# Four samples per Gram matmul, and shorter rings, in a DLRM tower

### Which function is being tuned?

```python
e = stack([tbl_f[ids[:, f]] for f in range(26)], axis=1)        # 2048 x 26 x 128
sd = einsum('bfd,bd->bf', e, dense_features)                    # 26 products
ss = einsum('bfd,bgd->bfg', e, e)
pairs = ss[:, iu, ju]                                           # 325 products, iu < ju
h = concatenate([dense_features, sd, pairs, dense_features], axis=1)
h = maximum(h @ W_top1 + b_top1, 0)                             # 607 -> 512
h = maximum(h @ W_top2 + b_top2, 0)                             # 512 -> 256
y = h @ W_top3                                                  # 256 -> 1
```

### What was edited?

The vectors of a sample now take 32 columns in `vecT` instead of 27 (the five more are zero), so that the columns of four neighbouring samples form a 128x128 operand, which is multiplied with itself. Of each 128x128 product the four 32x32 blocks on the diagonal are wanted. Four such products fill a bank, and the Gram uses four banks in turn (the two row banks and the two lookup banks). ScalarE copies blocks 0 and 1 of a bank, VectorE blocks 2 and 3, each with a copy of 32x104. VectorE turns and spreads a tile between the drains of the next, and sets two of the next quad's one-hot packs during the drains of the first tile, two more after the last. The one-hot ring has four buffers instead of six, the row ring five instead of six. The last layer is turned round (one weight column against 256 samples), its results lie on one partition, and they are stored in two transfers. The samples of a tile are ordered differently by the host's layout of the ids.

```diff
-    RING = 6
+    RING = 4
-    ROWS_RING = 6
+    ROWS_RING = 5
-    HALF = 16
+    GROUP = 4
+    RUNS = P // GROUP
+    SHARE = 4
+    GU = RUNS // SHARE
...
-    ROWS_AFTER_GRAM = {0: [15], 1: [16, 17]}
-    TURN_AFTER = {RING - 1: [0, 1, 2], RING + 1: [3]}
+    ROWS_AFTER_GRAM = {1: [15, 16, 17]}
+    TURN_AFTER_DRAIN, COPY_AFTER_DRAIN = 2, 5
+    PACKS_AHEAD = {2: 0, 5: 1}
...
-        vecT = sb("vecT", [P, QS, VECS])
+        vecT = sb("vecT", [P, QS, BL])
...
+        gram_bank = vec_bank + sum_bank
...
-            sp.dma_start(y.rearrange("(p t) o -> p (t o)", t=TILES), y_cols[:]).then_inc(y_stored, 16)
+            for h in range(2):
+                sp.dma_start(y.rearrange("(p h t) o -> h p (t o)", p=P, h=2)[h:h + 1],
+                             y_half[h].rearrange("o (p t) -> o p t", p=P)).then_inc(y_stored, 16)
...
+            nc.vector.memset(vecT[:, :, VECS:BL], 0.0)
...
+            def drain_gram(q, t):                                  # VectorE
+                tile = TQ * q + t
+                if tile >= 2:
+                    dve.wait_ge(tile_turned, tile - 1)
+                for k in range(GU):
+                    use = gram_at(q, t, k)
+                    dve.wait_ge(gram_filled, use + 1)
+                    for j in range(2, GROUP):
+                        last = nc.vector.tensor_copy(
+                            dots[BL * j:BL * (j + 1), tile % 2, SHARE * k:SHARE * (k + 1), :],
+                            gram_bank[use % 4][BL * j:BL * (j + 1), :].rearrange("c (g n) -> c g n", g=SHARE)[
+                                :, :, BL * j + 1:BL * j + VECS])
+                    last.then_inc(gram_high, 1)
+                    if t == 0 and k in PACKS_AHEAD and q + 1 < QUADS:
+                        set_pack(q + 1, PACKS_AHEAD[k])
+                    if t and k == TURN_AFTER_DRAIN:
+                        turn(tile - 1)
+                    if t and k == COPY_AFTER_DRAIN:
+                        spread_pairs(tile - 1)
...
-            for q in range(1, QUADS):
-                for p in range(PACKS):
-                    set_pack(q, p)
-                    for t in TURN_AFTER.get(p, []):
-                        turn(q - 1, t)
-            for t in range(TQ):
-                turn(QUADS - 1, t)
+            for q in range(QUADS):
+                if q:
+                    for p in range(RING, PACKS):
+                        set_pack(q, p)
+                for t in range(TQ):
+                    drain_gram(q, t)
+                if q + 1 < QUADS:
+                    for p in range(len(PACKS_AHEAD), RING):
+                        set_pack(q + 1, p)
+                turn(TQ * q + TQ - 1)
+                spread_pairs(TQ * q + TQ - 1)
...
-            def drain_gram(q, t, h):
-                tile, use = TQ * q + t, gram_at(q, t, h)
...
-                nc.scalar.copy(dots[:, tile % 2, h * HALF:(h + 1) * HALF, :],
-                               vec_bank[use % 2][:, 0:HALF * GC].rearrange("p (i f) -> p i f", f=GC)
-                               ).then_inc(vec_drained, 1)
+            def drain_gram(q, t):                                  # ScalarE
...
+                for k in range(GU):
+                    use = gram_at(q, t, k)
+                    act.wait_ge(gram_filled, use + 1)
+                    for j in range(2):
+                        last = nc.scalar.copy(
+                            dots[BL * j:BL * (j + 1), tile % 2, SHARE * k:SHARE * (k + 1), :],
+                            gram_bank[use % 4][BL * j:BL * (j + 1), :].rearrange("c (g n) -> c g n", g=SHARE)[
+                                :, :, BL * j + 1:BL * j + VECS])
+                    last.then_inc(gram_low, 1)
...
-            def gram(q, t, h):
-                into = gram_at(q, t, h)
-                free_vec(into)
-                for i in range(HALF):
-                    for j in range(4):
-                        s = t * P + BL * j + h * HALF + i
-                        last = nc.tensor.matmul(vec_bank[into % 2][BL * j:BL * j + GC, i * GC:(i + 1) * GC],
-                                                vecT[:, s, 0:GC], vecT[:, s, 1:VECS], start=True, stop=True)
-                last.then_inc(vec_filled, 1)
+            def gram(q, t):
+                for k in range(GU):
+                    use = gram_at(q, t, k)
+                    if use >= 4:
+                        free_gram(use)
+                    for g in range(SHARE):
+                        s0 = t * P + (SHARE * k + g) * GROUP
+                        four = vecT[:, s0:s0 + GROUP, :].rearrange("d s v -> d (s v)")
+                        last = nc.tensor.matmul(gram_bank[use % 4][:, g * P:(g + 1) * P], four, four,
+                                                start=True, stop=True)
+                    last.then_inc(gram_filled, 1)
...
-                for t in range(TD):
-                    for b in range(M2):
-                        last = nc.tensor.matmul(work_bank[use % 2][:, t:t + 1], h2[:, b, t * P:(t + 1) * P],
-                                                w3_sb[:, b:b + 1], start=(b == 0), stop=(b == M2 - 1))
+                for b in range(M2):
+                    last = nc.tensor.matmul(work_bank[use % 2][0:1, 0:DS], w3_sb[:, b:b + 1], h2[:, b, :],
+                                            start=(b == 0), stop=(b == M2 - 1))
```

More of the change, by code:

```diff
@@ L66, in build, with gram_at @@
     PAIRS_AFTER = {14: 2, 15: 3}
[L68 to L74, removed]
+    VEC_USES = 2 * GROUPS
+    def gram_at(q, t, k):
+        return GU * (TQ * q + t) + k
     def place(v):
@@ L81, in pairs_of @@
         return slice(end - 1, end - 1 - n if end > n else None, -1)
-    ids_v = ids.rearrange("(p t) f -> p t f", t=TILES)
     ctx = ExitStack()
@@ L98, in build @@
         xT = sb("xT", [P, 2, QS])
-        vecT = sb("vecT", [P, QS, VECS])
+        vecT = sb("vecT", [P, QS, BL])
         parts = sb("parts", [RP, PARTS, sum(CH), DIM], fp32r)
         onehot = sb("onehot", [RP, RING, PW, QS], fp32r)
-        idsT = sb("idsT", [NH, BATCH], fp16)
-        ids_i = vecT[0:NH, :, :].rearrange("n s v -> n (s v)")[:, 0:BATCH].bitcast(i32)
-        y_cols = sb("y_cols", [P, TILES])
+        lines = sb("lines", [65, BATCH], fp16)
+        idsT = lines[0:NH, :]
+        y_half = [lines[32 * (h + 1):32 * (h + 1) + 1, :].bitcast(fp32) for h in range(2)]
         pick = sb("pick", [NH, NH, P], fp16)
@@ L128, in build @@
         w_all = sb("w_all", [P, weights.shape[1] - HID1])
+        ids_i = w_all[0:NH, 0:BATCH].bitcast(i32)
         w1x = w_all[:, 0:HID1]
@@ L155, in build @@
         vec_filled, vec_drained = sem("vec_filled"), sem("vec_drained")
+        gram_filled, gram_low, gram_high = sem("gram_filled"), sem("gram_low"), sem("gram_high")
         work_filled, work_drained = sem("work_filled"), sem("work_drained")
@@ L167, in _ @@
         def _(sp):
-            sp.dma_start(ids_all[:], ids_v).then_inc(ids_loaded, 16)
+            sp.dma_start(ids_all[:], ids).then_inc(ids_loaded, 16)
             sp.dma_start(ids_i, ids_t).then_inc(ids_t_loaded, 16)
@@ L189, in _ @@
                 load_raw(n)
+            sp.wait_ge(ids_cast, 1)
             sp.dma_start(w_all[:], weights[:, HID1:]).then_inc(weights_loaded, 16)
@@ L196, in _ @@
             sp.wait_ge(work_drained, NW * DUOS)
-            sp.dma_start(y.rearrange("(p t) o -> p (t o)", t=TILES), y_cols[:]).then_inc(y_stored, 16)
-            sp.wait_ge(y_stored, 16)
+            for h in range(2):
+                sp.dma_start(y.rearrange("(p h t) o -> h p (t o)", p=P, h=2)[h:h + 1],
+                             y_half[h].rearrange("o (p t) -> o p t", p=P)).then_inc(y_stored, 16)
+            sp.wait_ge(y_stored, 32)
         @block.gpsimd
@@ L215, in _ @@
                 if g >= ROWS_RING:
-                    freed = g - ROWS_RING
-                    pool.wait_ge(vec_filled, rows_at(freed // (2 * GROUPS), freed % (2 * GROUPS)) + 1)
+                    pool.wait_ge(vec_filled, g - ROWS_RING + 1)
                 for n in range(FG):
@@ L257, in set_pack, with turn @@
                     ALU.is_equal).then_inc(pack_set, 1)
-            def turn(q, t):
-                tile = TQ * q + t
-                dve.wait_ge(vec_drained, gram_at(q, t, 1) + 1)
+            def turn(tile):
+                dve.wait_ge(gram_low, GU * (tile + 1))
+                dve.wait_ge(gram_high, GU * (tile + 1))
                 if tile:
@@ L265, in turn, with spread_pairs @@
                                     dots[:, tile % 2, :, :].rearrange("p i c -> p c i")).then_inc(tile_turned, 1)
+            def spread_pairs(tile):
                 if tile >= 2:
@@ L301, in copy_x @@
                 if q:
[L302 to L305, removed]
+                    act.wait_ge(gram_filled, GU * TQ * q)
+                nc.scalar.copy(vecT[:, :, place(0)].rearrange("d (t i j) -> d t j i", t=TQ, j=GROUP),
+                               xT[:, q % 2, :].rearrange("d (t j i) -> d t j i", t=TQ, j=GROUP)
```

(67 more changed lines are left out.)

### Where does the old version spend its time?

How to read it: one execution, slowest core, us unless ns; L and a number is a source line. 1 busy time by engine, 2 the same in 40 slices (tenths; PEclk the granted TensorE clock), 3 DMA queues, 4 the chain that set the end, 5 groups by cost and what they waited for, 6 DMA issues and landing times.

```text
span 550.1 us, 12229 instructions
## 1 busy us (share of the span) xinstructions
PE 371.7 (68%) x5424; PEld 292.8 (53%) x5424; DVE 231.8 (42%) x579; ACT 174.8 (32%) x221; POOL 277.8 (50%) x297
## 2 busy tenths in 40 slices
PE   2640767426369859945579849964469859975697
PEld 0420545315357747834367637843357648864576
DVE  5710759333135545532235545352226535404500
ACT  1400445122133324521233325341224325442122
POOL 7777466753507656664507656673506656600000
PEclk9885686856669869986569969977669978995699
DMA  8521262210102111211102111211101111100000
GB/s 198 144 53 52 69 204 66 63 44 23 41 4 54 44 38 47 64 43 42 36 8 54 43 39 43 70 45 30 37 15 45 43 45 42 48 13 4 4 0 2
DMA packets 11596, 26.94 MB, mean 49 GB/s; under 512 B 5032, under 2 KB 5160, under 8 KB 11408
## 3 DMA queue, kind: packets, MB, share of 16 engines
q0 software_dynamic: 9216, 18.89, 13.2%
q1 hardware_dynamic: 2328, 7.27, 4.8%
HBM read 26.14 MB, written 0.01 MB: 48 GB/s over the span
## 4 chain that ended last, share of the span: by engine, by line
PE 56%; issue 21%; another core or an unknown queue 9%; ACT 9%; POOL 4%; DVE 1%; DMA 1%
PE sum_bank L410 18%; PE vec_bank L436 12%; PE work_bank L462 8%; PE vec_bank L426 5%; PE work_bank L472 5%; ACT vecT L316 4%; POOL rows L221 4%; PE work_bank L458 3%; ACT vecT L310 3%; PE work_bank L450 2%; PE work_bank L481 2%; PE id_bank L396 1%; ACT late L342 1%; DVE onehot L253 1%
## 5 line engine op out<-in xcount | busy, mean ns | idle before, releaser
L221 POOL DMA_INDIRECT rows<-in_tbl,ids_all x288 | 275.0, 955 | 204.1 <-PE vec_bank L426 82.6
L253 DVE TENSOR_TENSOR onehot<-id_bank,row_f 125x1024 fp32r<-125x1024 f32 x128 | 152.3, 1221 | 171.6 <-PE sum_bank L410 65.2
L410 PE MATMUL sum_bank<-onehot,parts 125*128 125x512 f32 x512 | 166.2, 459 | 5.8 <-DVE onehot L253 3.5
L436 PE MATMUL vec_bank<-vecT 128*26 128x26 f32 x4096 | 67.9, 215 | 96.3 <-issue 71.1
L410 PEld LDWEIGHTS sum_bank<-onehot,parts 125*128 125x128 f32 x512 | 103.4, 214 | 32.5 <-issue 13.9
L436 PEld LDWEIGHTS vec_bank<-vecT 128*26 128x26 f32 x4096 | 56.5, 131 | 109.8 <-issue 80.9
L316 ACT COPY vecT<-vec_bank 128x512 f32<-128x512 f32 x72 | 85.7, 1206 | 74.6 <-remote 47.8
L264 DVE STREAM_TRANSPOSE late<-late 128x832 f32<-128x832 f32 x16 | 28.6, 1786 | 110.8 <-ACT late L325 110.8
L426 PE MATMUL vec_bank<-ident,rows 128*128 128x128 f32 x288 | 50.4, 305 | 10.0 <-issue 5.0
L325 ACT COPY late<-vec_bank 128x416 f32<-128x416 f32 x32 | 16.2, 507 | 120.9 <-PE vec_bank L436 120.9
L310 ACT COPY vecT<-sum_bank 128x512 f32<-128x512 f32 x32 | 39.0, 1220 | 44.2 <-remote 22.7
(11 more groups left out here) (23 smaller groups left out, 101.4 us busy)
## 6 DMA issues: line engine op xcount, KB each, us to landing
rows<-in_tbl,ids_all POOLq DMA_INDIRECT x288
late<-in_tbl SPq DMA_DIRECT2D x8, 480.0 KB
w_all<-in_weights SPq DMA_DIRECT2D x1, 1540.0 KB
xT<-in_dense_t SPq DMA_DIRECT2D x4, 256.0 KB
late<-in_weights SPq DMA_DIRECT2D x1, 256.0 KB
ids_all<-in_ids SPq DMA_DIRECT2D x1, 208.0 KB, 2.9
late<-in_tbl SPq DMA_DIRECT2D x8, 20.0 KB
vecT<-in_ids_t SPq DMA_DIRECT2D x1, 64.0 KB
```

The lines of the kernel that those rows point to most:

```text
L221: nc.gpsimd.indirect_dma_start(rows[:, g % ROWS_RING, n, t, :], None, tables[f], bass.IndirectOffsetOnAxis(ids_all[:, TD * d + t, f:f + 1], 0)
L253: nc.vector.tensor_tensor(onehot[:, use % RING, :, :], bass.AP(got.tensor, got.offset, [got.ap[0], [0, PW], [1, QS]]), bass.AP(numbers.ten ...
L410: last = nc.tensor.matmul(sum_bank[into % 2][:], parts[:, part, CH_AT[n] + c0 + c, :], onehot[:, use % RING, c, :], start=(p % PER == 0 an ...
L436: last = nc.tensor.matmul(vec_bank[into % 2][BL * j:BL * j + GC, i * GC:(i + 1) * GC], vecT[:, s, 0:GC], vecT[:, s, 1:VECS], start=True, s ...
```

### How long did it take before?

| what | value |
|---|---|
| time, median of three | 551.62 us |
| profiled execution: its own time, and its span | 551.94 us, 550.1 us |
| TensorE busy, matmuls and weight loads | 371.7 us and 292.8 us |
| VectorE, ScalarE, GpSimd busy | 231.8, 174.8, 277.8 us |
| Gram matmul records (L436), busy and mean | 4096, 67.9 us, 215 ns |
| idle time of TensorE just before them, of it with no visible cause ("issue") | 96.3 us, 71.1 us |
| ScalarE's copies of the Gram banks (L325), 128x416 | 32, mean 507 ns |
| one-hot packs on VectorE (L253) | 128, mean 1221 ns |
| share of TensorE in the chain that ended last; of "issue" in it | 56%, 21% |
| mean granted clock of TensorE | 0.798 |

### Did it help?

Change in run time: +7.4%.

The changed kernel takes 596.69 us (median of ten, 589.59 to 602.6) against 553.26 us for the kernel before on the same chip: a ratio of 1.074, 95% interval 1.069 to 1.078. The ratio leaves out three executions that fell in a slower state, so it isn't quite the quotient of the medians. The kernel is slower by 7.4%. The profiled execution took 591.77 us, its span is 590.0 us.

What follows compares the result with a forecast made beforehand. With instruction supply no longer limiting, matmul width was to bound the Gram stretches at 35 to 36 us each, VectorE close behind. Stretch changes of -9, about -3 twice and +5 made 10 us less than 550.1: 541 us, range 524 to 560.

Steps and rivals of the forecast that it cites:

- Small matmuls are limited by the supply of instructions, and this limit goes: Gram stretches: TensorE's unexplained idle time is instruction supply; 64 pairs of records a tile instead of 256 end it.
- A 128x128 fp32 matmul costs 0.22 us, 28 us a stretch: Gram stretches: two records of 0.11 us per wide matmul, 32 matmuls or 7.0 us a tile, 28 us a stretch.
- A lower clock costs 2 us a stretch: Start of each Gram stretch: about 2 us added for TensorE starting at the lower clock.
- VectorE takes 7.1 us a tile and stays hidden: Gram tiles: 16 PSUM copies of about 0.2 us, plus turning and spreading, 7.1 us, hidden while four banks cover its pauses.
- The rival named in the prediction: VectorE in the Gram: 0.3 us PSUM copies, tile 8.7 us, stretch 41, kernel near 563; chance of slower 0.16.
- The first three stretches, longer than the last before the change, come down to its 35 to 36 us: Gram stretches of the first three quads: 45.3 us falls by 9, 38.6 and 37.7 by about 3 each.
- Shorter rings, last layer and store are level: Outside the Gram: lookups barely notice shorter rings, last layer level, output store in two transfers costs about a microsecond.

### Why was the prediction wrong?

The forecast was 541 us, 10 us less; measured were 596.7 us, 43 us more (1.074 of before). The main cause: VectorE was given half of the Gram's drains on top of turning and spreading, and TensorE has to wait for its last drain, in the middle of every Gram stretch and at the end of the first three. With one of VectorE's two blocks moved to ScalarE and nothing else changed, the ratio falls from 1.074 to 1.032 (1.023 to 1.042), 56% of the loss; the four stretches fall from 201 to 180 us and the last from 41.3 to 34.1 us. The wait in the middle is longer than the banks ask for: the row groups write into the two row banks, which VectorE left before TensorE's last Gram matmul of the tile had ended, but the kernel makes them wait for all four (3.06 us in the last stretch, 12.7 us in the four). Letting them wait for the row banks alone wasn't tried.

- *Small matmuls are limited by the supply of instructions, and this limit goes.* The limit went: the idle time with no visible cause before the Gram's records, 71.1 us, is 9.1 us after. That it was the supply of instructions is an inference; the packets of the instruction queue agree with it (43 of them, 0.70 MB, before and 19, 0.31 MB, after).
- *A 128x128 fp32 matmul costs 0.22 us, 28 us a stretch.* Right in size: the records start 0.112 us apart at full clock, 0.224 us a matmul, 28.7 us a stretch. The small ones took 25.5 us of the last stretch with their idle gaps (30.9 less the 5.4 us for rows and pairs between them). So in that stretch the new form had no gain to offer, only a loss of 3.2 us. A measured pair is close: with most of the drain work left out, the last stretch took 33.9 us with the wide matmul and 31.2 with four small ones in its place.
- *A lower clock costs 2 us a stretch.* Mis-sized. Some 200 of 1024 matmul records ran at half rate, 21 us in all, 5.3 a stretch. The old Gram, idle half of its time, had a mean clock of 0.59 to 0.68, and its time was mostly gaps; the dense new one is busy nearly all the time between its stops, and a long stop can cost twice, as waiting and in the matmuls behind it. In the last stretch TensorE waited 3.06, 0.76 and 1.10 us around the row groups, and the clock was at its lower level from 537.9 to 544.7 us. With the block moved to ScalarE the waits were 1.25, 0.76 and 1.10 us, and the clock stayed at its upper level (1.00 over the stretch, instead of 0.88). The Trainium skill, "TensorE: Matmul & The Clock Gate", part 1, says that the default state is throttled and activity releases the throttle; the trace agrees in that the level came back while Gram matmuls ran densely again.
- *VectorE takes 7.1 us a tile and stays hidden.* This is the step that failed. Its copies from PSUM take 0.28 us each (1.13 us for four) and not 0.2: 4.5 us for sixteen, and 8.3 us a tile with 1.8 and 2.1 for turn and spread. No row stood behind the 0.2: the 26 copies of the spread start 0.08 us apart. 8.3 us is more than TensorE's 7.2, and the backlog was not hidden by the four banks: TensorE waited it out before the row groups (3.1 to 3.3 us in each stretch) and before the next lookups (2.8 us, three times). The rival named in the prediction, small copies of 0.3 us and a stretch of 41 us, had the right engine, the right number for the last stretch (41.3) and a kernel time that was too short (563 us). The number is partly luck, as it added up VectorE's time for a tile, and that total doesn't set the stretch: with the row groups moved out of it, the same copies, turns and spreads went with a last stretch of 31.3 us. The Trainium skill, "VectorE: DVE Perf Modes", section "The TRN2 errata", gives 120 cycles plus one per element at 0.96 GHz for a copy out of PSUM without a faster mode; an estimate by it is 233 ns for 104 elements. The trace has 269 ns: nearer than my 0.2 us, still short.
- *The first three stretches, longer than the last before the change, come down to its 35 to 36 us.* Failed too, and measured against the forecast it is the largest part of the missing time. I took their excess for instruction supply alone. Before the change the three together took 36.5 us more than three times the last one; in the changed kernel, with almost none of that idle time left, they take 36.2 us more (51 to 55 us against 41), and with the block moved to ScalarE 43.9 us more (48 to 50 against 34). GpSimd's gathers run only in these three. With the row groups moved among the lookups, few gathers fell into the stretches, and these took 38.3, 38.6, 34.8 and 31.3 us; but the lookups grew by 71 us, and that kernel took 605.5 us. So the excess goes with the gathers and rows, wherever they are put; by which mechanism is open. I had also read the third stretch as 37.7 us; up to the next lookup it is 44.6, and the four were 160.2 us, not 151.8.
- *Shorter rings, last layer and store are level.* Right as far as the windows show: the lookups went from 359.1 to 356.5 us, the end from 30.7 to 32.1. No run put the old rings back, so what they cost inside the Gram stretches is not shown.

What stays open is the rest, 3.2% after the block is moved. In the last stretch 34.1 us stand against 30.9, which the matmuls' width (28.7 against 25.5 us) accounts for. In the three others the excess over the kernel before is 17 us together. That width has a like share there was only argued, and one comparison speaks against it: with most of the drain work left out in both, small matmuls were slower than wide ones in these stretches (50.8 against 44.0 us in the second). Why ScalarE and VectorE start late at one moment during gathers was not isolated; leaving out the gathers wasn't tried.

### What carries over to other kernels?

Before an engine that already has long jobs is given a share of draining, add up its work for one turn of the banks, with small-copy times from PSUM (0.28 us for 32x104 here), and look for the points where the matmul engine waits for its last drain: a backlog that buffers hide in a steady stream is paid there in full. At each such point let the wait name only the banks that are written next. If the matmuls are dense, a stop can cost a second time in the clock: here one of 3.06 us was followed by half-rate matmuls, and one of 1.25 us at the same place was not. And before taking an idle gap as the price of many small instructions, ask whether the replacement's array time is really less than the small instructions and their gaps together; here it was 28.7 against 25.5 us in the stretch without gathers. Last, an excess that goes with other work in a stretch, here gathers, should not be booked to the part that is changed.

### What was not expected of the hardware?

- Halving the records of a Gram matmul (fp32r, one instead of two) gave no shorter matmul in the stretches with gathers: the granted clock fell to 0.51, and one record took the 0.22 us of two. (The kernel as a whole took 580.9 us instead of 596.7; why, beside a last stretch of 33.9 us instead of 41.3, was not worked out.)
- Small matmuls did worse than wide ones in the stretches with gathers, and better in the one without: in the new banks the second stretch took 55.3 us with them and 51.0 with wide ones, while in the last stretch, without gathers, it was 35.3 against 41.3.
- During gathers ScalarE and VectorE both took up a long-filled bank at the same instant (287.07 us in the changed kernel), when ScalarE had been idle for 6.5 us and VectorE for 4.7 us.
